# Six passes for the first layer's matrix blocks, record loads on two queues, and later batch slots in a graph kernel

## The edit

Layer 0 takes its 62 blocks in three groups (0 to 41, 42 to 55, 56 to 61), and each group in both halves of columns, so that there are six passes. The first two passes are copied out of PSUM by ScalarE, the other four are added by VectorE. The number of edges of each node is now counted by TensorE with extra multiplications in both halves, where VectorE added up the columns of the second half before. The gathers of layer 0 start four scatter steps earlier. The loads of records alternate between SP's and ScalarE's queues. In the attention layer the small steps of a batch move to later slots: TensorE's from 3, 5, 6 and 8 to 4, 6, 8 and 12, VectorE's from 4, 5, 6, 7 and 8 to 5, 6, 7, 9 and 11, ScalarE's from 5, 7 and 9 to 7, 10 and 13. Only TensorE's are shown in the diff. Also a semaphore now stands for two pairs of gathered rows, and its wait allows GpSimd up to 32 instead of 16 pairs ahead of VectorE. Some unchanged or renamed lines are left out below.

```diff
@@ -54,13 +54,18 @@
 GX = 8
 NG = -(-NX // GX)
 SG = 4
-FIRSTX = 76
+FIRSTX = 72
 EARLY = 24
 LOGC = 13
 NCOL = 1 << LOGC
 ROWS = NX * P
 HALF = (25 * P, 24 * P)
 BANKS = -(-HALF[0] // 512)
+STAGES = ((0, 42), (42, 56), (56, NX))
+PASSES = [(h, a, b) for a, b in STAGES for h in range(2)]
+NBANK = (BANKS, -(-HALF[1] // 512))
+KEPT = [sum(NBANK[h] for h, _, _ in PASSES[:p]) for p in range(len(PASSES) + 1)]
+DONE = [sum(b - a for _, a, b in PASSES[:p]) for p in range(len(PASSES) + 1)]
 AB = 4
 FB = 4
 ZERO = NB * P
...
 
+        def runs_loaded(eng, kind, i, q):
+            n = i * FB + q
+            first = nc.values_load_multi_w_load_instructions(
+                bids[96:97, bass.ds(n * RUN, RUN)], engines=[kind], min_val=0, max_val=P * NC,
+                skip_runtime_bounds_check_because="it is clamped to the empty records")[1]
+            if later(i, q, FB, FB):
+                eng.wait_ge(s_runout[q], 16 * i)
+                eng.sem_inc(s_step, 1)
+                eng.wait_ge(s_drt, n - FB + 1)
+                eng.sem_inc(s_step, 1)
+            for k in range(RUN):
+                eng.dma_start(fix[:, q, 2 * k:2 * k + 2, :].rearrange("p c w -> p (c w)"),
+                              lin_dram[bass.ds(first[k], PAIR), :].rearrange("(p c) w -> p (c w)", c=2)).then_inc(s_run[q], 16)
+
+        def bank_size(h, b):
+            return min(512, HALF[h] - b * 512)
...
@@ -585,32 +610,37 @@
                          tiles[0:full, 0, 5:6].rearrange("(j p) w -> p j w", p=P), allow_slow_non_contiguous=True).then_inc(s_tile, 16)
             sp.dma_start(tile1[0:NC - full, NJ - 1:NJ], tiles[full:NC, 0, 5:6], allow_slow_non_contiguous=True).then_inc(s_tile, 16)
 
+            def runs(i, q):
+                if q % 2:
+                    runs_loaded(sp, ET.SP, i, q)
+
             def local_rows(i, b):
                 n = i * FB + b
                 sp.wait_ge(s_drc, n + 1)
                 sp.dma_start(drow[bass.ds(n * 2 * RUN, 2 * RUN), :], drb[:, b, :]).then_inc(s_drs[b], 16)
-            steps(sp, NP // RUN, FB, [(0, local_rows)])
+            sp.wait_ge(s_known, 2)
+            steps(sp, NP // RUN, FB, [(0, runs), (2, local_rows)])
             sp.wait_ge(s_known, 4)
 
-            def adjacency(layer, h):
-                c = h * HALF[0]
-                for w in range(NX):
-                    n = number(layer, h, w)
-                    if n < NX:
+            def part(n, h, w):
+                if n >= AB:
+                    sp.wait_ge(s_apass, n - AB + 1)
+                if n - AB >= DONE[-1]:
+                    sp.wait_ge(s_acol, len(PASSES) + n - AB - DONE[-1] + 1)
+                sp.dma_start(abuf[:, n % AB, 0:HALF[h]], atab[w * P:w * P + P, h * HALF[0]:h * HALF[0] + HALF[h]])\
+                    .then_inc(s_ain[n % AB], 16)
+            for p, (h, a0, b0) in enumerate(PASSES):
+                for w in range(a0, b0):
+                    if h == 0:
                         sp.wait_ge(s_prog, sp.value_load(bids[0:1, P + w:P + w + 1], min_val=1, max_val=NS))
                         sp.sem_inc(s_step, 1)
-                    if n >= AB:
-                        sp.wait_ge(s_apass, n - AB + 1)
-                    if n - AB >= NX:
-                        sp.wait_ge(s_acol, n - AB + 2 - NX)
-                    sp.dma_start(abuf[:, n % AB, 0:HALF[h]], atab[w * P:w * P + P, c:c + HALF[h]]).then_inc(s_ain[n % AB], 16)
-            for layer in range(2):
-                for h in range(2):
-                    if layer == 1 and h == 0:
-                        for k in range(NQ):
-                            sp.wait_ge(s_trow, k + 1)
-                            sp.dma_start(ntab(tab1)[:, of(k), :], tabx[:, of(k), :]).then_inc(s_tab, 16)
-                    adjacency(layer, h)
+                    part(DONE[p] + w - a0, h, w)
+            for k in range(NQ):
+                sp.wait_ge(s_trow, k + 1)
+                sp.dma_start(ntab(tab1)[:, of(k), :], tabx[:, of(k), :]).then_inc(s_tab, 16)
+            for h in range(2):
+                for w in range(NX):
+                    part(number(1, h, w), h, w)
 
             def stream(pas, dram):
 
@@ -778,14 +808,14 @@
                 if later(i, s, SLOTS, SLOTS):
                     pool.wait_ge(f_msg, n - SLOTS + 1)
                     pool.sem_inc(s_clear, 1)
-                if later(i, s, SLOTS, GOT):
-                    pool.wait_ge(f_z, n - GOT + 1)
+                if s % 2 == 0 and later(i, s, SLOTS, 2 * GOT):
+                    pool.wait_ge(f_z, n - 2 * GOT + 2)
                 pool.sem_inc(s_clear, 1)
                 for u in range(2):
                     gp.indirect_dma_start(
                         out=rows[:, s, u, :], out_offset=None, in_=tab2,
                         in_offset=bass.IndirectOffsetOnAxis(ap=recb[:, y, 2 * j + u, 0:1].bitcast(I32), axis=0))\
-                        .then_inc(f_got[s % GOT], 16)
+                        .then_inc(f_got[s // 2 % GOT], 16)
 
             def gathers(pas, table):
...
@@ -867,24 +886,24 @@
             steps(act, NP // RUN, FB, [(0, runs), (2, runs_out)])
             for b in range(FB):
                 act.wait_ge(s_runout[b], 16 * (NP // RUN // FB))
+            def keep(done, h):
+                act.wait_ge(s_apass, done)
+                for b in range(NBANK[h]):
+                    sc.activation(sumt[:, bank_columns(h, b)], ps[:, b, 0:bank_size(h, b)], ACT.Copy).then_inc(s_evict, 1)
+
+            for p in range(2):
+                keep(DONE[p + 1], PASSES[p][0])
             act.wait_ge(s_prog, NS)
             act.wait_ge(s_ready, at_stage["x_zero"])
             act.dma_start(x[:, 0:FULL, :], a["x"][0:FULL * P, :].rearrange("(w p) f -> p w f", p=P)).then_inc(s_x, 16)
             act.dma_start(x[0:REST, FULL, :], a["x"][FULL * P:N, :]).then_inc(s_x, 16)
 
-            def keep(layer):
-                for h in range(2):
-                    act.wait_ge(s_apass, number(layer, h, NX))
-                    for b in range(-(-HALF[h] // 512)):
-                        c = slice(h * HALF[0] + b * 512, min(h * HALF[0] + b * 512 + 512, h * HALF[0] + HALF[h]))
-                        sc.activation(sumt[:, c], ps[:, b, 0:c.stop - c.start], ACT.Copy).then_inc(s_evict, 1)
-
-            keep(0)
             act.wait_ge(s_sq, 1)
             sc.activation(st[:, 3, :], st[:, 2, :], ACT.Sqrt).then_inc(s_sd, 1)
             slots([(0, lambda k: squares_act(act, k, k + 1, cs)), (1, lambda k: root_act(act, k, 2 + k)),
                    (2, lambda k: norm_act(act, k, k + 1))])
-            keep(1)
...
@@ -1071,41 +1090,62 @@
                               start=True, stop=True)
                 last.then_inc(s_deg, 1)
 
-            def adjacency(layer):
+            def products(n, h, w, first, final):
+                pe.wait_ge(s_ain[n % AB], 16 * (n // AB + 1))
+                for k in range(3):
+                    for b in range(NBANK[h]):
+                        if w == first and k == 0 and n:
+                            kept(n, b)
+                        last = mm(ps[:, b, 0:bank_size(h, b)], partx[k][:, w, :], abuf[:, n % AB, b * 512:b * 512 + bank_size(h, b)],
+                                  start=(w == first and k == 0), stop=(w == final and k == 2))
+                return last
+
+            def kept(n, b):
+                if n < DONE[-1]:
+                    p = DONE.index(n)
+                    pe.wait_ge(s_evict, KEPT[p - 1] + min(b + 1, NBANK[PASSES[p - 1][0]]))
+                elif n > DONE[-1]:
+                    pe.wait_ge(s_evict, KEPT[-1] + b + 1)
+
+            def sums_first():
+                for p, (h, a0, b0) in enumerate(PASSES):
+                    for w in range(a0, b0):
+                        n = DONE[p] + w - a0
+                        if h == 0 and w % GX == 0:
+                            pe.wait_ge(s_split, w // GX + 1)
+                        products(n, h, w, a0, b0 - 1)
+                        if p and w == a0:
+                            pe.wait_ge(s_acol, p)
+                        for b in (0, 6, 1, 2, 3, 4, 5):
+                            if b < NBANK[h]:
+                                last = mm(ps[0:NBANK[h], 7, 0:bank_size(h, b)], mark[:, BANKS - 1 - b:BANKS - 1 - b + NBANK[h]],
+                                          abuf[:, n % AB, b * 512:b * 512 + bank_size(h, b)],
+                                          start=(w == a0 and b == 0), stop=(w == b0 - 1 and b == 5))
+                        last.then_inc(s_apass, 1)
+                        if p == len(PASSES) - 1 and w == a0:
+                            columns_of_rows(0, 6)
+                pe.wait_ge(s_acol, len(PASSES))
+                columns_of_rows(1, 7)
+
+            def sums_second():
                 for h in range(2):
-                    banks = [min(512, HALF[h] - b * 512) for b in range(-(-HALF[h] // 512))]
...
@@ -1535,35 +1575,43 @@
                 dve.wait_ge(s_qe, NQ * layer + k + 1)
                 means_dve(k)
 
```

(98 more changed lines are left out.)

## What the kernel has to compute

```python
edge_index = jnp.stack([src, dst])
x = _layernorm(x + L0(x, x_clique, edge_index, W, b))
x = _layernorm(x + L1(x, edge_index, W, b))
x = _layernorm(x + L2(x, edge_index, ...))        # attention, 4 heads
x = _layernorm(x + L3(x, edge_index, edge_attr_3, ...))
# L0
summed = segment_sum(x_clique[edge_index[1]], edge_index[0])
count = segment_sum(ones, edge_index[0])
out = (summed / maximum(count, 1)[:, None]) @ W.T + b
# L2
m = leaky_relu(xl[src] + xr[dst], 0.2); alpha = sum(m * att, -1)
ealpha = exp(alpha - segment_max(alpha, dst)[dst])
w = ealpha / (segment_sum(ealpha, dst)[dst] + 1e-16)
out = segment_sum(xl[src] * w, dst)
```

## The kernel as it stood

| what | before |
|---|---|
| median of three runs | 7997.73 us (7992.53 to 8000.28) |
| profiled execution | 7994.84 us, span 7993.1 us |
| busy share of the span: PE, DVE, ACT, POOL | 69%, 59%, 29%, 63% |
| mean granted TensorE clock | 0.665 |
| 1100 to 1800 us, granted clock | 0.52, then 0.50 |
| scatters (L750) in 2100 to 2200, 2200 to 2300, 2300 to 2400 us | 79, 36, 0 |
| count multiplications (L1090) in 1900 to 2000 us, all slices | x126 in 27.26 us; x434 in 93.92 us from 1800 to 2300 us |
| 3500 to 5500 us: PE, DVE, ACT, POOL busy | 1196, 1650, 1394, 1453 us |
| 4900 to 5100 us: gathers L785 on POOL | 147, busy 145.75 us |

### Profiler output for the unedited kernel

The page is one execution under the profiler, slowest core; times in us unless marked ns, Lnnn a source line. Parts: engine busy times, 40 slices in busy tenths (PEclk is TensorE's granted clock), DMA queues, the critical chain, the costliest instruction groups (busy, mean ns, idle before and its releaser), DMA issues. The chain is left out here.

```text
span 7993.1 us, 115871 instructions
## 1 busy us (share of the span) xinstructions
PE 5533.3 (69%) x25316; PEld 3649.5 (46%) x25317; DVE 4704.4 (59%) x12713; ACT 2339.9 (29%) x10229; POOL 5045.2 (63%) x5046
## 2 busy tenths in 40 slices
PE   2565621119778998355665665556599999999995
PEld 2565610003234445244554555445455555555553
DVE  3687871111057988888888888886644444444444
ACT  0000000000002002166776776677322222222225
POOL 4777777777710700777777777773177777777773
PEclk8788755559888999566666666666755555555555
DMA  9611101125345654233232233224022222222224
GB/s 354 212 8 8 8 5 23 22 30 163 91 153 160 202 188 128 73 81 80 77 80 76 76 80 78 75 76 58 26 55 55 55 55 55 55 55 55 55 55 39
DMA packets 679217, 654.93 MB, mean 82 GB/s; under 512 B 531005, under 2 KB 565018, under 8 KB 670554
## 3 DMA queue, kind: packets, MB, share of 16 engines
q0 software_dynamic: 160640, 230.49, 13.6%
q1 hardware_dynamic: 357758, 302.70, 13.2%
q10 hardware_dynamic: 160348, 116.45, 4.5%
HBM read 522.52 MB, written 126.66 MB: 81 GB/s over the span
## 5 line engine op out<-in xcount | busy, mean ns | idle before, releaser
L785 POOL DMA_INDIRECT big<-tab,big x1664 | 1688.1, 1014 | 1044.7 <-DMA big<-recd_dram 446.5
L799 POOL DMA_INDIRECT g<-tab,rec x1664 | 1576.7, 948 | 827.4 <-issue 453.0
L750 POOL DMA_INDIRECT atab<-x x1568 | 1554.3, 991 | 594.1 <-issue 593.8
L932 ACT ACTIVATE msg<-big,g 128x32 f32<-128x32 f32 x6656 | 1494.8, 308 | 251.8 <-PE ps L1195 242.3
L1195 PE MATMUL ps<-msg,oh 128*128 128x136 f32 x3328 | 867.6, 404 | 459.9 <-DVE big L1697 354.7
L1846 DVE TENSOR_TENSOR oht<-ps,g 128x256 f32<-128x256 f32 x832 | 352.9, 424 | 1200.0 <-issue 525.7
L1261 PE MATMUL ps<-msg,oh 128*128 128x129 f32 x3328 | 1021.1, 462 | 31.8 <-DVE big L1521 31.5
L1261 PEld LDWEIGHTS ps<-msg,oh 128*128 128x128 f32 x3328 | 777.0, 323 | 573.7 <-ACT msg L972 327.6
L1251 PE MATMUL ps<-w31b,zt 16*128 16x256 f32 x1664 | 1012.8, 710 | 5.4 <-ACT zt L965 5.4
L1195 PEld LDWEIGHTS ps<-msg,oh 128*128 128x128 f32 x3328 | 672.2, 277 | 585.9 <-issue 348.6
L972 ACT ACTIVATE msg<-oht 128x256 f32<-128x256 f32 x832 | 346.4, 416 | 1646.8 <-DVE oht L1846 1591.9
(11 more groups left out here) (360 smaller groups left out, 7544.4 us busy)
## 6 DMA issues: line engine op xcount, KB each, us to landing
big<-atab SPq DMA_DIRECT2D x124, 800.0 KB, 4.7
atab<-big ACTq DMA_DIRECT2D x62, 1568.0 KB, 8.5
big<-atab SPq DMA_DIRECT2D x124, 768.0 KB, 4.6
xr<-drow SPq DMA_DIRECT2D x105, 512.0 KB
big<-tab,big POOLq DMA_INDIRECT x1664
g<-tab,rec POOLq DMA_INDIRECT x1664
atab<-x POOLq DMA_INDIRECT x1568
xr<-lin_dram ACTq DMA_DIRECT2D x832, 8.0 KB
```

The source lines that it names most:

```text
L750: gp.indirect_dma_start(out=atab1, out_offset=bass.IndirectOffsetOnAxis(ap=idxall[:, t:t + 1], axis=0), in_=cntall[:, t:t + 1], in_offset= ...
L785: gp.indirect_dma_start(out=rows[:, s, u, :], out_offset=None, in_=tab2, in_offset=bass.IndirectOffsetOnAxis(ap=recb[:, y, 2 * j + u, 0:1] ...
L799: gp.indirect_dma_start(out=g[:, s, u, 0:D], out_offset=None, in_=table, in_offset=bass.IndirectOffsetOnAxis(ap=rec[:, k, 2 * (q % 2) + u, ...
L932: sc.activation(msg[:, s % 2, u, h * C:h * C + C], rows[:, s, u, h * C:h * C + C], ACT.Copy, scale=wback[:, y, 0, u, j * H + h:j * H + h + 1])
```

## A guess before measuring

The prediction took layer 0 to be bound by its start, then a nearly always busy TensorE, and attention by nearly full GpSimd: 7998 - 140 (layer 0) - 60 (attention), about 7795 us, range 7735 to 7860 us.

## Timing with the edit

The kernel now needs 1.7% less time.

The kernel takes 7857.89 us (median, 7856.56 to 7861.97) after the change and 7998.25 us before; the ratio is 0.9825, with a 95% interval from 0.9813 to 0.9837. That is 140 us less. The profiled execution of after has a span of 7860.2 us, 132.9 us less than before.

What follows compares the result with a forecast made beforehand.

Steps and rivals of the forecast that it cites:

- The mechanism: Attention layer: VectorE waits 149 us on TensorE in 2100 us, as TensorE stands in batch steps; later slots remove most.
- The term that was mis-sized: Attention layer: GpSimd's real waits on VectorE, less the issue they hide, are about 90 us; 60 us counted as gained.
- Layer 0 was forecast at 140 us: Layer 0: six passes and an earlier start end it near 2390 us instead of 2530, 140 us less.
- one queue's issue bound the record steps: Record steps before layer 0: near 2.9 us each; split over two queues 1.7 to 2.0 us, ending near 1600 us.
- its rival: Record steps: load, store and reload latency binds, start stays at 1800 us; with other costs, 8030 us; slower 0.03.
- the gate that the forecast had seen: Layer 0's start: gathers from step 72, about 1655 us, become the gate; TensorE starts near 1690 us.
- The second failed step: Layer 0's length: TensorE's work is 693 us, 80 us of it new counting, nearly always busy with short stalls.
- One reading of the forecast: Layer 0 before the change: second half runs after the last scatter, about 2245 us; its 62 blocks take 240 us.
- Layer 1 and layer 3 were forecast unchanged: Layer 1 and layer 3: untouched by the change, no gain counted.

Runs made afterwards that it cites:

- run 16: Not a label: gathers "may run 16 pairs ahead" of VectorE, the look-ahead kept in the kernel before with only later batch slots; 7896.94 us, ratio 0.9874.

## Looking back

### Why the prediction was right, and where its steps were wrong

The time, 7857.89 us, lies in the range of 7735 to 7860 us, but only just: 203 us less were forecast, and 140 us came. Layer 0 gave 108 us less than forecast and the attention layer 42 us more. That the total still fell into the range is luck in part, as these two errors have opposite signs.

**The main cause is in the attention layer.** With only the small softmax steps moved to later slots, the kernel took 7896.94 us, 101 us of the 140. The mechanism was forecast and held. TensorE works through its program in order; when it stands at a small step of the softmax that VectorE has not yet prepared, it does not expand the next rows either, and VectorE then waits for those. With the later slots alone, TensorE's standing at these steps fell from 329 to 216 us in 1900 us of that layer, and VectorE's waits for expanded rows from 199 to 51 us. Then VectorE keeps ahead, and GpSimd's gathers set the pace: 1.319 us each, of which 1.015 us are busy and about 0.305 us issue. The term that was mis-sized is the gain, 60 us forecast and 102 measured. The forecast took GpSimd's waits on VectorE in most of the layer, less the issue time that they hide, got about 90 us, and then counted 60 us without naming what should keep the rest. A sum from the same rows was nearer: 1664 gathers times (1.014 + 0.306) us are 2196 us, against 2285 us from first to last gather before. The trace after shows 2194 us. The remaining 11 us came behind the last gather, where the time to the last sum of messages went from 128 to 117 us.

**With the later slots in place, the longer look-ahead brought next to nothing.** When GpSimd's gathers may run 16 pairs ahead of VectorE they took 2200 us, with 32 pairs 2194 us, and with 8 pairs 2217 us. Once VectorE is the faster one on average, a few pairs of slack are enough.

**Layer 0 was forecast at 140 us and gave 32.** Two steps of the forecast failed.

The first is that one queue's issue bound the record steps (each loads a run of records, renumbers it and stores it again), so that two queues would bring a step from 3 us to between 1.7 and 2.0 us. It came to 2.78 us, from 3.04 us, and the first matrix block began at 1771.6 us, not near 1690. The forecast named its rival, latency of load, store and reload, with a start at 1800 us. The truth lies near that rival, but the wait is not for a free buffer: eight buffers in place of four changed a step only to 2.74 us. Each queue's program is in order: behind its newest loads stand the stores of earlier steps, and the second of these waits for VectorE, whose program comes to those rows only once a load issued at the same time has landed. So only two steps are in flight, and both queues stand for a load that takes 3.7 us from its first issue to VectorE's start. With eight buffers and the stores four steps behind, a step took 2.14 us, the gathers from step 72 (1649.5 us) became the gate that the forecast had seen, the first block began at 1664.9 us, and the kernel took 7775 us, 92 us less than with eight buffers and the stores two steps behind. In that kernel the last block of layer 0 ended at 2388 us, where 2390 us had been forecast for the change. With four buffers a lag of four cannot work, as a load would wait for a store that stands behind it in the same program; a lag of three was not tried, nor was the longer lag with a single loading queue.

The Trainium skill, "DMA: Bandwidth & Descriptors", section "Issuing engines are not separate DMA queues", says that DMAs issued from several engines run on the same 16 DMA engines and that spreading them saves only the time to issue them. The runs agree: four loads take 1.95 us to issue, so that spreading the steps over two queues can save about 1 us for each, and a step got 0.26 us shorter in the change and 0.90 us with the longer lag. The Trainium skill, "DMA: Bandwidth & Descriptors", section "Anatomy of one DMA", puts the fixed cost of a transfer that GpSimd issues at about 2 us, mostly until the landing is confirmed. For these loads, which SP and ScalarE issue, the trace has a similar figure: 1.8 us from the end of the four issues to VectorE's start on the rows (1745.82 to 1747.61 us).

The second failed step is the length of layer 0. The forecast took the six passes for 693 us and short stalls, and set them behind an early start. From first to last block it is 720 us after (1771.6 to 2491.9), and it was 719 us before (1812.3 to 2531.2): the new order together with its counting shortened nothing. The blocks that TensorE had waited for, 108 us before, are nearly all there in time, with 17 us of such waits left, 91 us less. But TensorE also took over the counting of the second half, which VectorE had done beside it, and those multiplications take 90.5 us more, where the forecast had 80. With the counting left out in 56 of the 62 blocks, layer 0 became 86 us shorter and the kernel took 7762 us. So in the sum, layer 0 gave the earlier start, 41 us, and 9 us of that went behind the last block, where the counts of the last half are added and turned into columns: from the last block to the first projection it was 5.6 us and is 14.8 us. The whole miss of layer 0, 140 us forecast and 32 measured, is then the start (82 us too early), the length (some 20 us too short) and this tail.

The new order is still what makes an early start count. In the kernel with the old order and only the attention part changed, the first block came 20.7 us later than before (1833.0 against 1812.3), and the first gather of the attention layer only 4.6 us later (3206.2 against 3201.6): there TensorE waits for the scatters in any case. With the new order, eight buffers and the longer lag of the stores let the first block begin 107 us earlier than in the change, and the first projection came 104 us earlier.

One reading of the forecast was loose without harm to its sum: it let the second half of layer 0 begin before the change at the last scatter, near 2245 us. Its first block began at 2279.9 us, as two blocks of the first half still came behind the last scatter, and that is why the layer ended at 2531 us and not at 2245 + 240.

Layer 1 and layer 3 were forecast unchanged, and they are: layer 3 with its preparation takes 2378 us before and 2379 us after.

### What to carry to other kernels

Where an engine paces a stretch by a fixed cost for each instruction, multiply that cost, gap included, by the count, and compare it with the stretch: the difference is what removing everyone else's waits can give, and here it was given in full. Work moved out of a tail into an engine's idle time gains only if what comes with it (here the counting) is smaller than the idle time, so set the engine's whole sum from first to last block against the old one before counting on the gap. When a second queue is added, look how long both stand between their issues: if they stand for a landing, let the stores lag further behind the loads, with the buffers that this needs. Here the second queue took a step from 3.04 to 2.78 us, and the longer lag on top of it from 2.74 to 2.14 us.

### What the runs showed of the hardware

Seven counting multiplications with only seven output rows took as long as seven with 128 output rows, in the timeline of after:

```profile
1782.63 1.51 PE L1099 MATMUL ps<-big,xr 128*128 128x512 bf16 x7
1784.08 1.51 PE L1121 MATMUL ps<-big,dinv 128*7 128x512 bf16 x7
```

GpSimd's scatters kept a pace of 77 to 80 in 100 us from 1900 to 2200 us, while the matrix blocks were read beside them and the DMA share was 0.48 to 0.51; before the change, at a share of 0.19 to 0.20, they ran at 79 to 80. The last of them began 4 us later than before.
